# Moving attention steps, weight loads and normalisations within a software-pipelined layer kernel

## The diff under test

- The output product of attention (o_unit) starts three units earlier for all blocks but the second, whose later steps move three units back; the gate product gets a free unit after its fourth step.
- At the start, x is loaded ahead of the constants, and seven of the eight wkv loads wait for x. The split of the scales into bf16 parts moves behind the first attention and uses other buffers.
- The output stores move from the end of a block to the start of the next, behind a weight load.
- between and final run on ScalarE as scale and bias; VectorE forms the bias (minus_mean). GpSimd keeps the addition of b2.
- The product gg runs on VectorE, in the step after its scan.
- Scale rows and rescaling run two tiles ahead of their use instead of one.

```diff
-def o_unit(i):
-    return F2 + 16 + 2 * i
+def o_unit(b, i):
+    return F2 + (16 if b == 1 else 13) + 2 * i
+
+
+def turn_b(b):
+    return F2 + (36 if b == 1 else 33)
+
+
+def fr_unit(b, i):
+    return turn_b(b) + 2 + i + i // 4
...
+                    for t in range(2):
+                        for u in range(4):
+                            scale(t, u)
                 for m in range(32):
                     up(b, 1, m)
                     if b == 0:
-                        scale(m // 2 + 1, 2 * (m % 2))
-                        scale(m // 2 + 1, 2 * (m % 2) + 1)
+                        scale(m // 2 + 2, 2 * (m % 2))
+                        scale(m // 2 + 2, 2 * (m % 2) + 1)
...
+            def between(b, j):
+                act.wait_ge(v_nC, 4 * b + j + 1)
+                act.wait_ge(v_zC, 4 * b + j + 1)
+                act.activation(out=acc[b % 2][j][:], in_=acc[b % 2][j][:], func=AF.Identity,
+                               scale=rs["C"][:, 0, j:j + 1],
+                               bias=rs["C"][:, 2, j:j + 1]).then_inc(a_nC, 1)
+
+            def final(b, j):
+                act.wait_ge(v_nD, 4 * b + j + 1)
+                act.activation(out=acc[b % 2][j][:], in_=acc[b % 2][j][:], func=AF.Identity,
+                               scale=rs["D"][:, 0, j:j + 1],
+                               bias=rs["D"][:, 2, j:j + 1]).then_inc(a_f, 1)
...
-            for w in range(2):
-                act.wait_ge(v_sc, 5 + 6 * w)
-                for i in range(3):
-                    tv = acc[1][2 + i // 2][0:96, :].bitcast(BF16)[:, D * (i % 2):D * (i % 2 + 1)]
-                    act.activation(out=srt[32 * i:32 * (i + 1), w * D:(w + 1) * D],
-                                   in_=tv[32 * i:32 * (i + 1), :], func=AF.Copy).then_inc(a_srt, 1)
...
+                    if b == 0 and 10 <= m < 16:
+                        w, i = divmod(m - 10, 3)
+                        act.wait_ge(v_sc, 11)
+                        act.activation(out=srt[32 * i:32 * (i + 1), w * D:(w + 1) * D],
+                                       in_=split_scales(w, i)[32 * i:32 * (i + 1), :],
+                                       func=AF.Copy).then_inc(a_srt, 1)
+                    if b and m == 3:
+                        for j in range(0 if split_of(b - 1, 1) == 8 else TT - 1, TT):
+                            final(b - 1, j)
...
+                    if m % 3 == 2 and m < 12:
+                        between(b, m // 3)
                     att.to(F2 + m)
+                if split_of(b, 1) < 8:
+                    att.to(F2 + 44)
+                    for j in range(TT - 1):
+                        att.to(F2 + 45 + j)
+                        final(b, j)
...
+            def gather_wkv(b, c):
+                x = 8 * b + c
+                ve.wait_ge(a_rc, x + 1)
+                ve.wait_ge(v_ca, x + 1)
+                if b:
+                    ve.wait_ge(p_o, 8 * b)
+                ve.tensor_tensor(out=gg[:, 512 * c:512 * (c + 1)], in0=ek[(16 * b + c) % 3][:],
+                                 in1=bb[x % 3][:], op=OP.mult).then_inc(v_gg, 1)
+
+            def minus_mean(g, j, done):
+                ve.scalar_tensor_tensor(out=rs[g][:, 2, j:j + 1], in0=mv[g][:, j, 0:1], scalar=-1.0,
+                                        in1=rs[g][:, 0, j:j + 1], op0=OP.mult,
+                                        op1=OP.mult).then_inc(done, 1)
...
+                    if c:
+                        gather_wkv(b, c - 1)
...
-                yield F2 + 32
+                yield o_unit(b, 7) + 1
...
+            ve.wait_ge(v_pre, 2)
+            Stream(attention(0)).to(END - 1)
             for w in range(2):
-                sf = acc[1][w][0:96, :]
+                sf = scales_in(w)
                 ve.wait_ge(c_sc[w], 48)
                 if w:
-                    ve.wait_ge(a_srt, 3)
                     ve.tensor_scalar_mul(out=sf, in0=sf, scalar1=0.5).then_inc(v_sc, 1)
                     ve.wait_ge(v_sc, 6)
                 for i in range(3):
-                    tv = acc[1][2 + i // 2][0:96, :].bitcast(BF16)[:, D * (i % 2):D * (i % 2 + 1)]
...
-                for c in range(KT):
-                    yield KU[c] + 1
-                    x = 8 * b + c
-                    po.wait_ge(a_rc, x + 1)
-                    po.wait_ge(v_ca, x + 1)
-                    if b:
-                        po.wait_ge(p_o, 8 * b)
-                    po.tensor_tensor(out=gg[:, 512 * c:512 * (c + 1)], in0=ek[(16 * b + c) % 3][:],
-                                     in1=bb[x % 3][:], op=OP.mult).then_inc(g_gg, 1)
...
-                po.wait_ge(v_zC, n)
-                po.tensor_scalar(out=a[:], in0=a[:], scalar1=mv["C"][:, j, 0:1],
-                                 scalar2=rs["C"][:, 0, j:j + 1], op0=OP.subtract,
-                                 op1=OP.mult).then_inc(g_n, 1)
-                po.wait_ge(g_n, n)
+                po.wait_ge(a_nC, n)
...
-            def final(b, j):
-                a = acc[b % 2][j]
-                po.wait_ge(v_rsD, 4 * b + j + 1)
-                po.tensor_scalar(out=a[:], in0=a[:], scalar1=mv["D"][:, j, 0:1],
-                                 scalar2=rs["D"][:, 0, j:j + 1], op0=OP.subtract,
-                                 op1=OP.mult).then_inc(g_f, 1)
-
-            for c in range(KT):
+            po.dma_start(out=hid[:, 0:2048], in_=wkvd[0]).then_inc(ldH[0], 16)
+            po.wait_ge(x_in[TT - 1], 16)
+            for c in range(1, KT):
...
-                    yield F2 + 38 + 4 * hf
+                    yield fr_unit(b, 4 * hf + 3)
...
+            load_x(0, 0)
+            load_x(0, 1)
             sp.dma_start(out=vec[:], in_=vecd).then_inc(c_vec, 16)
+            load_x(0, 2)
+            load_x(0, 3)
             sp.dma_start(out=ident[:], in_=identd).then_inc(c_id, 16)
             for w, sd in ((0, s1d), (1, s2d)):
                 for g in range(3):
-                    sp.dma_start(out=acc[1][w][32 * g:32 * (g + 1), :], in_=sd).then_inc(c_sc[w], 16)
-            for j in range(TT):
-                load_x(0, j)
+                    sp.dma_start(out=scales_in(w)[32 * g:32 * (g + 1), :],
+                                 in_=sd).then_inc(c_sc[w], 16)
...
-                        if w == 0 and b and m == 3 and split_of(b - 1, 1) < 8:
-                            store_out(b - 1, TT - 1)
-                        if w == 0 and b and m % 3 == 2 and m < 12 and split_of(b - 1, 1) == 8:
-                            store_out(b - 1, m // 3)
+                        if w == 0 and b and m == 1 and split_of(b - 1, 1) < 8:
+                            for j in range(TT - 1):
+                                store_out(b - 1, j)
...
+                        if w == 0 and b and m == 5:
+                            for j in range(0 if split_of(b - 1, 1) == 8 else TT - 1, TT):
+                                store_out(b - 1, j)
...
-                            if w == 1 and j:
+                            if b == NB - 1 and w == 1 and j:
...
```

More of the change, by code:

```diff
@@ L168, in build_program @@
         v_acD, v_agD, v_rsD, v_nw = sem("v_acD"), sem("v_agD"), sem("v_rsD"), sem("v_nw")
-        v_dq, v_fin = sem("v_dq"), sem("v_fin")
-        g_gg, g_add, g_n, g_b2, g_f = sem("g_gg"), sem("g_add"), sem("g_n"), sem("g_b2"), sem("g_f")
+        v_dq, v_fin, v_nC, v_nD = sem("v_dq"), sem("v_fin"), sem("v_nC"), sem("v_nD")
+        v_gg, g_add, a_nC, g_b2, a_f = sem("v_gg"), sem("g_add"), sem("a_nC"), sem("g_b2"), sem("a_f")
         vcol = lambda o, c: vec[:, o + c:o + c + 1]
@@ L181, in mixv, with scales_in, split_scales, rina_f @@
             return t[:].bitcast(BF16)[:, 512 * (c % 4):512 * (c % 4 + 1)]
-        def ring_f(n):
+        def scales_in(w):
+            return TC[0:96, 2048 * w:2048 * (w + 1)].bitcast(F32)
+        def split_scales(w, i):
+            return (bb if w else ek)[i][0:96, :].bitcast(BF16)
+        def rina_f(n):
             i, k = n % NF, n // NF + 1
@@ L200, in tile_r @@
         def tile_r(b, i):
-            return ring_f(i) if b == 0 else ring_a(aseq(b, 8 + i))
+            return rina_f(i) if b == 0 else ring_a(aseq(b, 8 + i))
         def tile_o(b, i):
             if b == 0:
-                return ring_f(4 + i) if i < 2 else ring_a(i - 2)
+                return rina_f(4 + i) if i < 2 else ring_a(i - 2)
             return ring_a(aseq(b, 12 + i))
@@ L209, in tile_fr @@
             if b == 0:
-                return ring_f(5 + i) if i else ring_a(2)
+                return rina_f(5 + i) if i else ring_a(2)
             return ring_a(aseq(b, 16 + i))
@@ L321, in attention @@
                 for i, (hf, j) in enumerate(o_order(b)):
-                    yield o_unit(i)
+                    yield o_unit(b, i)
                     out = enter(b, 28 + i)
@@ L332, in attention @@
                     ins.then_inc(p_o, 1)
-                yield F2 + 33
+                yield turn_b(b)
                 pe.wait_ge(v_zB, 4 * b + 4)
@@ L339, in attention @@
                     hf, j = divmod(i, TT)
```

(80 more changed lines are left out.)

## The computation

```python
xn = ln(x); xp = shift(xn)                      # shift by one row
k = mix(xn, xp, mix_k) @ Wk;  v = mix(xn, xp, mix_v) @ Wv
r = sigmoid(mix(xn, xp, mix_r) @ Wr)
a_t = ew * a_(t-1) + exp(k_t) * v_t             # scans over rows
b_t = ew * b_(t-1) + exp(k_t)
x1 = x + (r * a / (b + 1e-8)) @ Wo
yn = ln(x1); kk = relu((0.5*yn + 0.5*shift(yn)) @ Wfk) ** 2
x2 = layernorm(x + x1 + sigmoid(yn @ Wfr) * (kk @ Wfv))
h  = layernorm(x2) @ ((q1 - 128) * s1) + b1     # int weights, a scale per 128 rows
x3 = x2 + 0.5 * (silu(h) @ ((q2 - 128) * s2) + b2)
out = layernorm(x2 + x3)
```

## Where the time went without the edit

| | us |
|---|---|
| median of 3 runs | 2728.34 (2724.68 to 2730.05) |
| the profiled execution: its time | 2730.07 |
| the profiled execution: span of the slowest core | 2728.4 |
| spans of the eight cores | 2709.1 to 2728.4 |
| TensorE busy | 2444.7 (90%) |
| VectorE busy | 1295.6 (47%) |
| ScalarE busy | 788.8 (29%) |
| GpSimd busy | 548.3 (20%) |

### One profiled run, no edit

How to read it: one execution, slowest core, us unless ns; L and a number is a source line. 1 busy time by engine, 2 the same in 40 slices (tenths; PEclk the granted TensorE clock), 3 DMA queues, 4 the chain that set the end, 5 groups by cost and what they waited for, 6 DMA issues and landing times.

```text
span 2728.4 us, 38337 instructions; the slowest of 8 cores (2709.1 to 2728.4 us)
## 1 busy us (share of the span) xinstructions
PE 2444.7 (90%) x11419; PEld 1123.1 (41%) x11648; DVE 1295.6 (47%) x2391; ACT 788.8 (29%) x1330; POOL 548.3 (20%) x279
## 2 busy tenths in 40 slices
PE   2778878879998899999999899998999899998988
PEld 1333333334444444444444444444444344443443
DVE  5764545665623655426634456236543466233212
ACT  3343131014331333215241243214242152312040
POOL 1221240220311204110131204012141202212031
PEclk9889899989999999999999999999999999999999
DMA  9689977765444544445444544445443544434443
GB/s 204 163 187 214 221 163 170 171 195 161 149 137 138 182 154 147 134 152 182 143 148 159 176 151 144 156 148 170 154 140 132 196 151 148 139 124 160 134 143 121
DMA packets 119248, 433.85 MB, mean 159 GB/s; under 512 B 13648, under 2 KB 13648, under 8 KB 119056
## 3 DMA queue, kind: packets, MB, share of 16 engines
q1 hardware_dynamic: 106960, 387.33, 42.7%
q0 software_dynamic: 12096, 44.05, 10.8%
HBM read 414.55 MB, written 60.82 MB: 174 GB/s over the span
## 4 chain that ended last, share of the span: by engine, by line
PE 75%; DVE 10%; DMA 9%; issue 4%; POOL 1%; ACT 1%; DVEq 1%; SPq 0%; ACTq 0%; POOLq 0%
PE ps L379 28%; PE ps L399 25%; PE ps L329 4%; PE ps L348 4%; PE ps L318 4%; PE ps L307 3%; PE ps L300 3%; DVE z L682 2%; DMA wF<-wfv 2%; PE ps L277 1%; DMA s_fv<-wF 1%; DMA wA<-s_fr 1%; DMA wF<-s_fk 1%; DMA wF<-wfk 1%; DMA x<-xcore 1%
## 5 line engine op out<-in xcount | busy, mean ns | idle before, releaser
L399 PE MATMUL ps<-wF,hid 128*128 128x512 bf16 x4012 | 924.3, 382 | 25.6 <-DMA wF<-wfv 12.8
L399 PEld LDWEIGHTS ps<-wF,hid 128*128 128x128 bf16 x4096 | 401.5, 98 | 510.1 <-issue 37.6
L379 PE MATMUL ps<-TB,wF 128*128 128x512 bf16 x2003 | 457.6, 386 | 59.8 <-DMA wF<-s_fk 44.5
L379 PE MATMUL ps<-TC,wF 128*128 128x512 bf16 x2008 | 461.2, 381 | 32.7 <-DVE wF L875 24.8
L379 PEld LDWEIGHTS ps<-TB,wF 128*128 128x128 bf16 x2048 | 201.8, 99 | 311.6 <-issue 83.3
L379 PEld LDWEIGHTS ps<-TC,wF 128*128 128x128 bf16 x2048 | 200.2, 98 | 277.8 <-issue 47.7
L640 ACT ACTIVATE hid<-ps,vec 128x512 bf16<-128x512 f32 x256 | 175.9, 687 | 403.4 <-PE ps L379 403.1
L622 ACT ACTIVATE hid<-ps 128x512 bf16<-128x512 f32 x256 | 152.6, 597 | 369.8 <-PE ps L379 369.8
L999 POOL TENSOR_TENSOR gg<-ek,bb 128x512 bf16<-128x512 f32 x64 | 90.9, 1421 | 804.3 <-DVE sml L778 804.2
L1026 POOL TENSOR_SCALAR acc<-acc,mvD,rsD 128x1024 f32<-128x1024 f32 x31 | 118.2, 3814 | 499.0 <-DVE rsD L675 499.0
L858 DVE SCALAR_TENSOR_TENSOR acc<-acc,ps 128x512 f32<-128x512 f32 x64 | 43.7, 687 | 364.1 <-PE ps L399 363.5
(11 more groups left out here) (106 smaller groups left out, 2182.9 us busy)
## 6 DMA issues: line engine op xcount, KB each, us to landing
wF<-s_w SPq DMA_DIRECT2D x224, 512.0 KB, 3.5
wF<-s_fk SPq DMA_DIRECT2D x112, 512.0 KB, 4.1
wF<-s_fv SPq DMA_DIRECT2D x112, 512.0 KB, 3.4
wA<-s_kv SPq DMA_DIRECT2D x56, 512.0 KB, 4.8
x<-xcore SPq DMA_DIRECT2D x32, 512.0 KB, 6.7
wF<-q POOLq DMA_DIRECT2D x32, 512.0 KB, 7.3
s_w<-wF SPq DMA_DIRECT2D x32, 512.0 KB, 6.7
out<-acc SPq DMA_DIRECT2D x31, 512.0 KB, 3.6
```

The costliest lines, as they stand in the source:

```text
L379: ins = pe.matmul(ps[m % 4][:], tile[:, o:o + 128], src[:, 512 * k:512 * (k + 1)], start=(i == 0), stop=(i == KT - 1))
L399: ins = pe.matmul(ps[j][:], hid[:, 512 * m + 128 * j:512 * m + 128 * (j + 1)], tile[:, 512 * u:512 * (u + 1)], start=(m == 0), stop=(m == 31))
```

## Expected

TensorE, busy 2444.7 of 2728.4 us, was taken as the bound, leaving 284 us of idle time to gain. Gains of 17 + 40 + 32 + 6 + 15 = 110 us, less 8 us, gave 2626 us, range 2598 to 2665 us (8 in 10).

## On the chip

Change in run time: -3.6%.

The changed kernel takes 2630.43 us against 2728.72 us: a ratio of 0.9639, 95% interval 0.962 to 0.9658, or 98 us less. The profiled execution took 2631.76 us, with a span of 2630.2 us.

What follows compares the result with a forecast made beforehand.

Steps and rivals of the forecast that it cites:

- Start: Kernel start: with x loaded ahead of most wkv loads, TensorE starts at about 21 us instead of 40.75 us; counted as 17 us.
- Block starts: Weight waits at block starts (44.5 us): loads go first and ScalarE normalises sooner than GpSimd; gain 40 us.
- Attention steps: Attention in seven blocks: z three units ahead of its transposes gains 32 us; a spare unit in the gate product, 6 us.
- Rescaling: Dequantisation waits of 24.8 and 8.7 us: working two tiles ahead gives slack of two VectorE operations; gain 15 us.
- The 8 us taken off for waits that reappear: Deduction of 8 us from the summed gains, for waits reappearing behind those removed and for the DMA-limited first block.
- The strongest way to a slower time: VectorE products wait for ScalarE's reciprocal, late wkv loads stretch the first block: about 2745 us; chance of slower 0.03.

## Looking back

### Why the prediction was right in its total and wrong in its largest term

The forecast was 2626 us, a gain of 102 us; 98 us were measured. The total came out by luck, because errors of opposite sign cancelled: by the stretches of the profiled executions, block starts were forecast 31 us too high, and rescaling and the start together 20 us too low. The main cause of the gain is three edits, each shown by undoing it alone in the changed kernel: the attention's output product and normalisation put three units earlier (39 us slower when undone), rescaling two tiles ahead instead of one (31 us), and x loaded first (21 us). The fourth, weight loads ahead of the output stores, gave nothing by itself that could be measured: with the stores put back the ratio was 0.9636 for 0.9639, within 9 us.

- Start, forecast 17 us: right. TensorE starts at 23.8 us for 40.75 us, and with the old load order at 41.05 us, though the scale split stayed out of the way. So it is the order of the loads, not the split. The attention of block 0 is 21.5 us shorter.
- Block starts, forecast 40 us: wrong, and this is the step that failed. The forecast took nearly all of the 44.5 us for which TensorE waited on first-layer weights as a gain if the wait ended. The wait did end. But in both kernels, as block 2 shows, VectorE does not finish the last block's Newton steps, the small operations behind a normalisation's scale and bias, until 10 to 11 us into the block, and the normalised input z of the next attention is whole some 24 to 26 us in; while TensorE stood 7 to 8 us for weights, that was hidden. Then five blocks waited 6 us each for z instead (29.5 us). The five first layers of blocks 2 to 6 became 2 us shorter in all, and only that of block 7, which has no attention, 9.2 us. With the input transposes four units later the kernel took 2604.6 us (0.9533), and only there the old store places cost 25 us. Nor was ScalarE much sooner than GpSimd: with the stores put back SyncE's queue waited 138.4 us for it, for 153.0 us before.
- Attention steps, forecast 32 and 6 us: 38 us against 39 us when undone, and 32.7 us in the second layers of the profiles. The mechanism was right for the six waits of 4 us (24.0 us). The forecast also counted as one of these a wait of 14.5 us that lies in block 1's first layer, at the input transposes, which the three units do not move; that block's first layer became 1.8 us longer. The sum fitted by luck: the lower granted clock behind each wait of 4 us costs up to nearly as much again (busy time 149.9 us for 146.2 us in block 2), while a new wait of 1 to 2 us per block on the weight tiles of the output product takes some back (11.1 us in all), because the product now starts before its weights are there.
- Rescaling, forecast 15 us: mis-sized, 31 us when undone and 30 us in the profile. The forecast held that a slack of two VectorE operations, of 0.69 us each, would save under half of 33.5 us. It left out one row of waits for rescaled tiles (8.0 us, in the second products), and did not set the slack against one wait: the waits for tiles, 33 us in 23 waits of at most 2.3 us, all but vanished. The 8.7 us that it read as waits for tiles too are waits for a free bank; these stayed, at 12.7 us.
- The 8 us taken off for waits that reappear were far too few; 29.5 us came back from z and some 9 us from the output product's weights.
- The strongest way to a slower time, VectorE held up by the products it took from GpSimd, did not happen: VectorE stood only 10.1 us before them, none of it for ScalarE's reciprocal, and k and v products have no new wait. The product itself got shorter, 691 ns for 1421 ns in the mean. Something of the kind happened on ScalarE: it now waits for VectorE's bias before it normalises, and in block 1 that held back its evictions and TensorE, by 6.8 us.

What the move to ScalarE and VectorE gives by itself was not isolated. If the three edits simply add up they give 91 us of 98 us, and some 7 us are left for it and for the loads, which is near the uncertainty of one such difference; that they add up is not shown. Nor was it tried to shorten VectorE's Newton steps, which stand ahead of the late z.

### What to carry to other kernels

A wait that you remove may have been covering another engine's lateness. Before you count it, look at when the next inputs that the waiting engine needs are ready, on the clock of the shortened schedule: here z, some 24 us into the block. A part of the program that lacks the second chain, as the last block here, shows what the removal is worth by itself. And where small waits repeat because producer and consumer go in lockstep, set the slack against the length of one wait, not against their sum.

### What was not expected of the hardware

- A short wait of TensorE costs more than its length. After 4 us without work the granted clock fell to 0.50, 1.2 GHz, in the next 4 us and was 0.78 in the 4 us after (windows of the kernel with the old unit numbers, at 1096 and 1100 us); without that wait it stayed at 1.00. A second layer with a 4 us wait was 5.5 us longer, up to 3.7 us of which were busy time (15 of some 705 matmuls are missing from the trace of the one without). The price is not fixed: after the same 4 us wait at 1150.42 us of the kernel before the clock was 0.58 in the next 4 us and 0.99 in the 4 us after.
- VectorE's first scan took 1667 ns in the mean before and 1280 ns after, with the same 128 by 512 elements; its median was 1285 ns before already, and the longest 2352 ns. In the changed kernel GpSimd no longer forms the product beside it, and the longest is 1285 ns. The Trainium skill ("SBUF — State Buffer", section "SBUF: two separate sides") says that VectorE and GpSimd share a pair of ports under an exclusive lock, held for a whole instruction. The trace agrees with it: the 26 scans above 1.3 us all overlap a GpSimd product in time (that at 664.34 us took 2.35 us and began with a product of 1.27 us), and none that ran clear of one was longer than 1.285 us. A few scans that overlapped a product were not longer, and no run here moved the product alone.
